# Two graph convolutions that gather each block of 128 edges once, with the slot of a block looked up per item

### What is the reference?

```python
# reference, cut: x is (6250, 256), src and dst are (106250,)
x = x + segment_sum(edge_weight[:, None] * layernorm(x)[src], dst)   # first sum
x = x + moe(layernorm(x))                                            # 8 experts, top 2
def gcn_conv(h, W, b):
    h = (h * deg_out[:, None] ** -0.5) @ W
    return segment_sum(h[src], dst) * deg_in[:, None] ** -0.5 + b    # h[src]: the gather
h = relu(gcn_conv(layernorm(x), gW1, gb1))
x = x + layernorm(gcn_conv(h, gW2, gb2)) * gamma + beta
x = x + ffn_on_selected_rows(layernorm(x))
```

### Which lines change?

A convolution now gathers the 831 blocks once each, into 24 slots. Tables made during the first sum tell each item its block's slot (`ROW_C`), each four items the blocks that must have landed (`ROW_N`), and each four blocks the last product that uses them (`ROW_L`). TensorE reads slot offsets and counts into registers; SyncE turns the arrivals of four blocks into one count, and ScalarE turns products into releases of four slots. The first sum uses 24 slots too, with one semaphore for four slots. The source nodes in block order (`BSRC`) come by two small loads, seven transposes and copies after the first sum.

```diff
-    U = 16
+    U = 16
+    UM = UC = 24
...
+        def gathered(tag, g):
+            each = [16 * min(4, NBLK - 4 * k) for k in range(NB4)]
+            return CONV[tag] * sum(each[g % (UC // 4)::UC // 4]) + sum(each[g % (UC // 4):g + 1:UC // 4])
...
         def landed(eng, n):
-            for u in range(U):
-                eng.wait_ge(z(f"ring_dma{u}"), 16 * (n // U))
+            for u in range(0, UM, 4):
+                eng.wait_ge(z(f"ring_dma{u // 4}"), 64 * ((n - u + UM - 1) // UM))
... SyncE
+            sp.dma_start(SROW[:, 0:full, :], rec[0:full * P, 1, :].rearrange("(k i) j -> i k j", i=P)).then_inc(z("srow_in"), 16)
+            sp.dma_start(SROW[0:last, full, :], rec[full * P:NBLK, 1, :]).then_inc(z("srow_in"), 16)
...
+            def arrivals(tag):
+                for k in range(NB4):
+                    sp.wait_ge(z(f"conv_in{k % (UC // 4)}"), gathered(tag, k))
+                    sp.sem_inc(z(f"{tag}_landed"), min(4, NBLK - 4 * k))
... GpSimd
             def gathers(tag, table):
-                for i in range(NI):
-                    u = i % U
-                    if i >= U:
-                        pool.wait_ge(z(f"{tag}_mm"), i + 1 - U)
-                    g.indirect_dma_start(G[:, u, 0:D], None, table,
-                                         bass.IndirectOffsetOnAxis(ap=SRCI[:, i:i + 1], axis=0)
-                                         ).then_inc(z(f"ring_dma{u}"), 16)
+                for b_ in range(NBLK):
+                    u = b_ % UC
+                    if b_ >= UC and b_ % 4 == 0:
+                        pool.wait_ge(z(f"{tag}_free"), b_ - UC + 4)
+                    g.indirect_dma_start(GC[:, u, 0:D], None, table,
+                                         bass.IndirectOffsetOnAxis(ap=BSRC[:, b_:b_ + 1], axis=0)
+                                         ).then_inc(z(f"conv_in{u // 4}"), 16)
... ScalarE
             for i in range(NI):
-                u = i % U
+                u = i % UM
                 act.wait_ge(z("m_mm"), i + 1)
-                if i >= U:
-                    act.wait_ge(z(f"ring_dma{u}"), 16 * (i // U))
+                if i >= UM and i % 4 == 0:
+                    act.wait_ge(z(f"ring_dma{u // 4}"), 64 * (i // UM))
...
+            def releases(tag):
+                for k in range(0, NB4 - UC // 4):
+                    act.wait_ge(z(f"{tag}_mm"), act.value_load(ROW_L[:, k:k + 1], min_val=1, max_val=NI))
+                    act.sem_inc(z(f"{tag}_free"), 4)
... VectorE, tables
+                step(v.tensor_scalar(ROW_N, BLKF[:, 3:NI:4], 1.0, None, ALU.add))
...
+                step(v.tensor_scalar(ROW_C, BLKF[:, 0:NI], float(D + 1), None, ALU.mult))
...
+                v.tensor_tensor(CMPB, in_columns(ATK[:, 0:NIT], NB4), per_column(ENDS, NIT), ALU.is_le
+                                ).then_inc(z("pair_diag"), 1)
...
+                step(v.tensor_copy(ROW_L, ps[6 + r % 2][0:1, 0:NB4]))
... TensorE
             def item_products(tag):
...
+                def places(i):
+                    return (pe.value_load(ROW_N[:, i // 4:i // 4 + 1], min_val=1, max_val=NBLK),
+                            table_offsets(PE_, ROW_C[:, i:i + 4], (UC - 1) * (D + 1)))
+                after = places(0)
                 for i in range(NI):
-                    u = i % U
+                    if i % 4 == 0:
+                        need, offs = after
+                        pe.wait_ge(z(f"{tag}_landed"), need)
+                    if i % 4 == 1 and i + 3 < NI:
+                        after = places(i + 3)
                     pe.wait_ge(z(f"{tag}_oh"), i + 1)
-                    pe.wait_ge(z(f"ring_dma{u}"), 16 * (i // U + 1) + BEFORE[tag])
                     if i >= 8:
                         pe.wait_ge(z(f"{tag}_add"), i - 7)
-                    pe.matmul(ps[i % 8][:, 0:D + 1], OHP[:, i % (2 * OHN), :], G[:, u, 0:D + 1], start=True, stop=True
-                              ).then_inc(z(f"{tag}_mm"), 1)
+                    pe.matmul(ps[i % 8][:, 0:D + 1], OHP[:, i % (2 * OHN), :], GCf[:, bass.ds(offs[i % 4], D + 1)],
+                              start=True, stop=True).then_inc(z(f"{tag}_mm"), 1)
...
+            for k in range(NIT):
+                n = min(P, NBLK - k * P)
+                ins = pe.transpose(ps[6 + k // 4][:, k % 4 * P:k % 4 * P + n], SROWF[0:n, k, :], IDENT[0:n, 0:n])
+            ins.then_inc(z("bsrc_t"), 1)
```

More of the change, by code:

```diff
@@ L71, in gnn_program @@
     NB8 = NI // 8
+    NB4 = -(-NBLK // 4)
+    assert UM % 8 == 0 and UC % 4 == 0 and NI % 8 == 0
     W = D + 2
@@ L117, in gnn_program @@
         xn4_t = dram("ffn_in_rows", [T * P, D])
-        WORK = 4900
+        WORK = 6700
         SMALL = 2600
@@ L135, in gnn_program @@
         BRB = sb("brb", [P, NE + 1])
-        rows = sb("rows", [1, NIP + 2 * NPR], I16)
+        rows = sb("rows", [1, NIP + 2 * NPR + NI + NI // 4 + NB4], I16)
         etab = sb("etab", [1, NT + 4], I32)
@@ L167, in gnn_program @@
         ROW_D, ROW_SA, ROW_SB = rows[0:1, 0:NIP], rows[0:1, NIP:NIP + NPR], rows[0:1, NIP + NPR:NIP + 2 * NPR]
+        ROW_C, ROW_N, ROW_L = (rows[0:1, a_:a_ + n_] for a_, n_ in
+                               ((NIP + 2 * NPR, NI), (NIP + 2 * NPR + NI, NI // 4), (NIP + 2 * NPR + NI + NI // 4, NB4)))
         def carve(start, *sizes):
@@ L183, in gnn_program @@
         OHP = ta[:, 0:2 * OHN * P].rearrange("p (s n) -> p s n", n=P)
-        G, BOH8 = carve(0, U * W, 2 * 222)
+        G, BOH8 = carve(0, UM * W, 2 * 222)
         G = G.rearrange("p (u w) -> p u w", w=W)
+        GCf = work[:, 0:UC * (D + 1)]
+        GC = GCf.rearrange("p (u w) -> p u w", w=D + 1)
         BOH8 = [BOH8[:, k * 222:(k + 1) * 222].bitcast(BF16)[:, 0:9 * T].rearrange("p (j t) -> p j t", t=T) for k in range(2)]
@@ L194, in gnn_program @@
         QW = 4 * W
+        CMPB = reg_b[:, T * D + 3 * P:T * D + 3 * P + NIT * NB4].rearrange("p (k g) -> p k g", g=NB4)
+        ENDS = reg_b[:, T * D + 3 * P + NIT * NB4:T * D + 3 * P + (NIT + 1) * NB4]
+        at = T * D + 3 * P + (NIT + 1) * NB4
+        BLKF, BLKT = reg_b[0:1, at:at + NIP], reg_b[0:1, at + NIP:at + 2 * NIP].bitcast(I32)
+        assert at + 2 * NIP <= NE * HC * D
+        SROW = ta[:, 8 * P:8 * P + NIT * P].bitcast(I32).rearrange("p (k j) -> p k j", j=P)
+        SROWF = ta[:, 0:NIT * P].rearrange("p (k j) -> p k j", j=P)
+        BSRC = tables[:, 3 * NIP:4 * NIP].bitcast(I32)
         DGQ = reg_b[:, T * D:T * D + 3 * P].rearrange("p (k n) -> p k n", n=P)
@@ L320, in gnn_program @@
         CONST = 8
-        ROW_AT = (2, 7, 8, 9, 14, 15, 16)
+        ROW_AT = (2, 3, 4, 5, 10, 11, 12, 17, 18, 19)
         SUM_AT = NBA // 8 + 11
@@ L345, in gnn_program @@
         TILES_BEFORE = dict(rt=0, c1=T, c2=2 * T)
-        BEFORE = dict(p1=NI, p2=2 * NI)
+        CONV = dict(p1=0, p2=1)
+        def gathered(tag, g):
+            each = [16 * min(4, NBLK - 4 * k) for k in range(NB4)]
+            return CONV[tag] * sum(each[g % (UC // 4)::UC // 4]) + sum(each[g % (UC // 4):g + 1:UC // 4])
         def expert(engine, j):
@@ L427, in _ @@
             landed(sp, NI)
+            full, last = NBLK // P, NBLK % P
+            sp.dma_start(SROW[:, 0:full, :], rec[0:full * P, 1, :].rearrange("(k i) j -> i k j", i=P)).then_inc(z("srow_in"), 16)
+            sp.dma_start(SROW[0:last, full, :], rec[full * P:NBLK, 1, :]).then_inc(z("srow_in"), 16)
             for q in range(EARLY, NQ):
@@ L472, in _ @@
                 sp.dma_start(nodes(conv1_t, c), XR[:, c % 2, :, :]).then_inc(z(f"rows_out{c % 2}"), 16)
+            def arrivals(tag):
+                for k in range(NB4):
+                    sp.wait_ge(z(f"conv_in{k % (UC // 4)}"), gathered(tag, k))
+                    sp.sem_inc(z(f"{tag}_landed"), min(4, NBLK - 4 * k))
+            arrivals("p1")
             for c in range(NCH):
@@ L475, in _ @@
                 sp.dma_start(nodes(conv2_t, c), XR[:, c % 2, :, :]).then_inc(z(f"rows_out{c % 2}"), 16)
+            arrivals("p2")
             sp.wait_ge(z("p2_add"), NI)
@@ L548, in _ @@
                                      G[:, u, :], None, bounds_check=BASE2 + E2 - 1, oob_is_err=False
-                                     ).then_inc(z(f"ring_dma{u}"), 16)
+                                     ).then_inc(z(f"ring_dma{u // 4}"), 16)
             def network(tag, tiles, tiles_before, table, target, **_):
@@ L606, in _ @@
                 pool.wait_ge(*rows_out(k, 1))
+            pool.wait_ge(z("bsrc_set"), 1)
             gathers("p1", conv1_t)
@@ L740, in _ @@
                     ln_apply("ln3", c - 1, lambda i: X[:, (c - 1) * CH + i, :], lambda i: XR[:, (c - 1) % 2, i, :])
+            def releases(tag):
+                for k in range(0, NB4 - UC // 4):
+                    act.wait_ge(z(f"{tag}_mm"), act.value_load(ROW_L[:, k:k + 1], min_val=1, max_val=NI))
+                    act.sem_inc(z(f"{tag}_free"), 4)
+            releases("p1")
             inv_root("di", RM)
@@ L751, in _ @@
                              ).then_inc(z("relu1"), 1)
+            releases("p2")
```

(68 more changed lines are left out.)

### Where does the old version spend its time?

How to read it: one execution, slowest core, us unless ns; L and a number is a source line. 1 busy time by engine, 2 the same in 40 slices (tenths; PEclk the granted TensorE clock), 3 DMA queues, 4 the chain that set the end, 5 groups by cost and what they waited for, 6 DMA issues and landing times.

```text
span 5973.2 us, 57629 instructions
## 1 busy us (share of the span) xinstructions
PE 3977.4 (67%) x14288; PEld 2770.6 (46%) x14288; DVE 2564.5 (43%) x7821; ACT 968.4 (16%) x2299; POOL 3043.2 (51%) x2958
## 2 busy tenths in 40 slices
PE   1656667777788899999356655554755566565358
PEld 0333335555667588888133332332423333333257
DVE  8333234455575411111444444445444444444751
ACT  5333322222003422222100000000200000000422
POOL 0666666566200133333466666666366666665513
PEclk9777778899997899999566677666776665667769
DMA  2333336566686344443533333332333333333202
GB/s 77 109 104 105 105 109 187 176 197 189 204 248 218 97 116 107 116 107 90 153 92 92 94 92 92 93 92 73 93 92 94 92 93 92 92 94 93 86 15 32
DMA packets 326448, 672.30 MB, mean 113 GB/s; under 512 B 62227, under 2 KB 143636, under 8 KB 325999
## 3 DMA queue, kind: packets, MB, share of 16 engines
q0 software_dynamic: 153664, 378.10, 21.8%
q1 hardware_dynamic: 152014, 253.00, 14.3%
q10 hardware_dynamic: 20448, 37.52, 2.1%
HBM read 501.36 MB, written 174.87 MB: 113 GB/s over the span
## 4 chain that ended last, share of the span: by engine, by line
PE 20%; DVE 12%; another core or an unknown queue 10%; issue 5%; DVEq 4%; DMA 1%; ACT 1%; SPq 0%; POOL 0%; POOLq 0%; ACTq 0%
PE bank L1690 15%; DVE reg_b L1252 7%; DVEq L289 3%; DVE reg_a L1237 2%; PE bank L1645 2%; PE bank L1656 1%; PE bank L1617 1%; DVEq L1252 1%; DVE small L783 0%; DVE work L1404 0%; DMA conv_rows<-work 0%; PE bank L1678 0%; DVE work L1438 0%; ACT reg_b L649 0%
## 5 line engine op out<-in xcount | busy, mean ns | idle before, releaser
L1690 PE MATMUL bank<-work,reg_a 128*128 128x257 f32 x3520 | 1465.6, 556 | 1148.2 <-DVE reg_a L1237 809.7
L586 POOL DMA_INDIRECT work<-conv_rows,tables x1760 | 1668.9, 948 | 954.9 <-issue 374.4
L1690 PEld LDWEIGHTS bank<-work,reg_a 128*128 128x128 f32 x3520 | 798.2, 260 | 1815.6 <-DVE reg_a L1237 1192.1
L1252 DVE TENSOR_TENSOR reg_b<-reg_b,bank 128x257 f32 x1760 | 744.6, 423 | 1139.5 <-remote 600.9
L547 POOL DMA_INDIRECT messages<-work,small x880 | 890.9, 1012 | 535.7 <-ACT work L676 255.9
L1561 PE MATMUL bank<-reg_b,reg_a 128*128 x1760 | 612.0, 482 | 431.2 <-ACT work L676 211.2
L1237 DVE TENSOR_SCALAR reg_a<-iota,tables 128x128 f32<-128x128 f32 x1760 | 535.8, 305 | 274.3 <-issue 185.0
L1561 PEld LDWEIGHTS bank<-reg_b,reg_a 128*128 128x128 f32 x1760 | 364.5, 230 | 619.4 <-issue 579.5
L676 ACT ACTIVATE work<-bank,tables 128x256 f32<-128x256 f32 x880 | 398.8, 475 | 1047.2 <-PE bank L1561 685.9
L568 POOL DMA_INDIRECT residual_rows<-work,slot_t x112 | 177.9, 1588 | 478.2 <-DVE work L1221 306.9
L1574 PE MATMUL bank<-reg_b,reg_a 128*128 128x257 f32 x1544 | 383.8, 396 | 29.2 <-DVE reg_a L1106 16.8
(11 more groups left out here) (323 smaller groups left out, 3810.1 us busy)
## 6 DMA issues: line engine op xcount, KB each, us to landing
reg_b<-messages SPq DMA_DIRECT2D x316, 258.0 KB
reg_a<-in_L_ffn_W_dram SPq DMA_DIRECT2D x56, 1024.0 KB, 5.4
reg_a<-item_rows SPq DMA_DIRECT2D x110, 256.0 KB
work<-conv_rows,tables POOLq DMA_INDIRECT x1760
b_rows<-messages ACTq DMA_DIRECT2D x72, 258.0 KB
reg_b<-messages ACTq DMA_DIRECT2D x70, 258.0 KB
b_rows<-messages SPq DMA_DIRECT2D x56, 258.0 KB
messages<-work,small POOLq DMA_INDIRECT x880
```

The source lines that it names most:

```text
L586: g.indirect_dma_start(G[:, u, 0:D], None, table, bass.IndirectOffsetOnAxis(ap=SRCI[:, i:i + 1], axis=0)).then_inc(z(f"ring_dma{u}"), 16)
L1252: v.tensor_tensor(acc, acc, ps[i % 8][:, 0:D + 1], ALU.add).then_inc(z(f"{tag}_add"), 1)
L1690: pe.matmul(ps[i % 8][:, 0:D + 1], OHP[:, i % (2 * OHN), :], G[:, u, 0:D + 1], start=True, stop=True).then_inc(z(f"{tag}_mm"), 1)
```

### How long did it take before?

| quantity | value |
|---|---|
| median of 3 runs | 5970.62 us (5955.86 to 5975.67) |
| the profiled execution, its own time and span | 5974.86 us, 5973.2 us |
| GpSimd busy | 3043.2 us (51% of the span) |
| TensorE busy | 3977.4 us (67%) |
| VectorE busy | 2564.5 us (43%) |
| ScalarE busy | 968.4 us (16%) |
| mean busy share of the 16 DMA engines, 3200 to 3500 us | 0.32 |

### What was predicted before the run?

The prediction took GpSimd's gathers to bound both convolutions. From 5971 us it took 139 for fewer gathers, 60 for shorter waits and 90 in the first sum, and added 20: 5702 us, given as 5700, between 5530 and 5860.

### Faster or slower?

Change in run time: -1.5%.

The changed kernel takes 5875.98 us, the median of 8 runs (5868.64 to 5888.26), against 5967.06 us before (5955.86 to 5989.08): a ratio of 0.9846 (95% interval 0.983 to 0.9861), 91 us less.

The account below looks back on a forecast made before the run.

Parts of the forecast that it names:

- The step that gathers set the pace: Both convolutions: GpSimd's 1760 gathers at 1.42 us each set the pace, so removing 98 saves 139 us.
- The step that 24 slots reach further back and save 60 us of waits: Both convolutions: about 300 us are GpSimd's waits for a free slot; 24 slots instead of 16 save some 60 us.
- The step that the first sum gains 90 us from the same slots: First sum: 270 us of idle time before 880 scatters are waits; 24 slots, reaching at least 21 scatters back, save 90 us.
- The step that TensorE idles for data and so hides its register reads: TensorE: the added register reads stay hidden, as it often idles for data; no time was added for them.
- The added work, put at 20 us: First sum and behind it: added tables, two loads, transposes and copies cost about 20 us.
- The feared way to the slower side: Coarser arrivals and releases double the convolutions' 300 us of waits, first sum gains nothing: 6152 us; chance of slower 0.10.

### Why was the prediction wrong in size and right in direction?

The kernel became 91 us faster, 5875.98 us against 5967.06 us, where 5700 us was forecast, within 5530 to 5860.

**Main cause.** Each gather costs the convolutions about 1.4 us, and 98 of 1760 are gone: the two stretches of gathers fell by 117 us, of which added work took 23 us back. The forecast's other gains, 60 us of waits in the convolutions and 90 us in the first sum, did not come. With 98 gathers that nobody reads put back into the changed kernel, it took 6002.7 us, 127 us more. With no gathers in the convolutions at all it took 4859.86 us.

**The step that gathers set the pace, 98 x 1.42 = 139 us: right in the count, 22 us too large.** The two stretches of gathers fell from 1249.2 + 1249.8 us to 1191.3 + 1190.4 us, by 117 us. GpSimd's issue and the pause behind it, 1.25 us a gather, fell by 122 us. The other 0.17 us of a gather's 1.42 us were waits, and these did not fall with the number: they went from 304 to 309 us. A gather became 1.435 us instead of 1.42 us.

**The step that 24 slots reach further back and save 60 us of waits: wrong.** The forecast let the waits for a free slot shrink with the length of the ring. They are waits for TensorE, which frees slots late, in spells of about 10 us in which an item (one product of a block with a tile) takes 2.1 to 6.4 us instead of 0.86 us. The blocks had landed about 1.8 us after their issue and lay in their slots for some 26 us more. A ring that is full of landed data gains nothing from more slots: the waits were 304 us before and 309 us after, and with 16 slots in the changed kernel a gather still took 1.438 and 1.435 us and the kernel 5856.95 us.

**The step that the first sum gains 90 us from the same slots: wrong.** Its scatters took 1401.1 us before and 1399.0 us after with 24 slots, and 1382.5 us with 16. The forecast took the idle time before the scatters as waits that a longer ring shortens. The trace before puts 255.9 us of those 535.7 us down to ScalarE's messages. Of ScalarE's own idle time it puts 685.9 us down to TensorE's products, 287.0 us to nothing that it can name, and none to the landing of a scatter. By this reading GpSimd mostly waited for messages that weren't made yet, which no slot brings sooner; what held TensorE and ScalarE there was not tried alone.

**The step that TensorE idles for data and so hides its register reads: the reason wrong, the outcome right.** Of its 1157.4 us idle before products after the change, about 2 us inside the convolutions were ended by an arrival, and before the change a single wait of 68.9 us was. The register reads showed no cost, though: the same reads fitted into 685 us a convolution when plain loads took the gathers' place, against 1223 and 1194 us with gathers. With two of TensorE's waits made once for four items, a gather still took 1.433 and 1.430 us.

**The added work, put at 20 us: right.** The stretches between and behind the gathers grew by 3.7 + 3.2 + 7.1 + 9.1 = 23 us.

The sum of the forecast, -139 - 60 - 90 + 20, was thus -117 + 0 - 2 + 23 = -96 us in the profiled executions, where the first two terms together are the -117. The feared way to the slower side, coarser releases that double the waits, did not come: they stayed at 309 us.

A rival was that TensorE's own issue sets the pace and gathers only follow. It fell: without gathers all but one of the spells are gone (25 us of gaps of over 2 us between items in both convolutions), and with 98 more gathers the time in such gaps grew from 1089 to 1215 us. Of a gather's 1.43 us, 1.25 us are GpSimd's issue and the pause behind it, and 0.18 us its waits for TensorE. The issue alone doesn't set the sum: with gathers of 64 rows instead of 128, issued in 0.90 us instead of 0.95 us, the waits grew by as much and a gather took 1.434 and 1.435 us. With half the bytes of each row it took 1.438 and 1.435 us. Plain loads of as many bytes in as many transfers, issued by SyncE, bring no spell (4871.35 us). What in the gather holds TensorE up stays open, as does whether the issuing engine or the scattered rows matter. So does the part of the recording, which every run had: the traces of the kernels with gathers hold 572 to 695 updates of the count of the first convolution's 880 products, those without gathers 881.

### What carries over to other kernels?

Before a deeper ring is built, look at which side of it is empty: measure from landing to use. Here data lay ready for 26 us, so the consumer held the producer up and more slots gave nothing. A producer's average pace that stays put when ring, waits and sizes change is a cost per operation; count operations, and check the price by adding some that nobody reads (here 98 gathers, which lengthened the convolutions by 1.38 us each).

### What did the runs show of the hardware?

- A gather by GpSimd of 128 rows is issued in 0.95 us and follows the last one after 0.30 us, but a long series beside TensorE's products ran at 1.43 us each, also when 64 rows were issued in 0.90 us.
- While gathers run, TensorE falls about every 22 us into a spell of some 10 us, in which finished products are counted 4 to 5 us late. Some of its register instructions take 0.70 us instead of 0.04 us there (217 of 1760 over both convolutions), but with its waits made once for four items only 4 of 1760 did, and the spells stayed. With SyncE's plain loads at 160 GB/s there were none. All of this is of recorded runs.
- The Trainium skill ("DMA: Bandwidth & Descriptors", Issuing engines are not separate DMA queues) says that transfers run on the same 16 engines whoever starts them, and that starting them on several engines saves only the sequencer's time to do so. No run here tests this, as plain loads by SyncE in place of the gathers changed the kind of transfer with the engine: a convolution's products took 685 us instead of 1223 and 1194 us, and TensorE's spells went.
- TensorE's granted clock was 0.70 of full speed with the gathers, a mixture of 1.2 and 2.4 GHz, and 1.00 with the plain loads, where TensorE had no spells to idle in.
